# Layer 3 of a four-stage decoder: maxima products issued in pairs on two PSUM banks, two-tile value and output items, layer norm applied on ScalarE

**Trace summary.** The page is one execution under the profiler, slowest core; times in us unless marked ns, Lnnn a source line. Parts: engine busy times, 40 slices in busy tenths (PEclk is TensorE's granted clock), DMA queues, the critical chain, the costliest instruction groups (busy, mean ns, idle before and its releaser), DMA issues. The chain is left out here.

```text
span 2392.4 us, 37016 instructions
## 1 busy us (share of the span) xinstructions
PE 2100.4 (88%) x13428; PEld 1598.5 (67%) x13428; DVE 1519.5 (64%) x3321; ACT 1118.9 (47%) x1996; POOL 311.2 (13%) x410
## 2 busy tenths in 40 slices
PE   8677787999999999999936999998999998398888
PEld 7566674888888888888824454554555554277777
DVE  1666664677676776767734665765775684367777
ACT  0333332787776876867701454454554556100000
POOL 0001100000000000000011012122030020223333
PEclk9788897999999999999966899998998998688888
DMA  4111103000000000000023213122221320211110
GB/s 137 36 53 53 53 9 103 7 10 19 1 19 1 19 19 1 10 1 10 10 78 53 45 28 54 28 63 46 36 46 30 52 46 2 94 40 48 53 53 18
DMA packets 72678, 88.47 MB, mean 37 GB/s; under 512 B 15240, under 2 KB 63440, under 8 KB 72272
## 3 DMA queue, kind: packets, MB, share of 16 engines
q1 hardware_dynamic: 71392, 85.74, 14.3%
q10 hardware_dynamic: 1136, 0.73, 0.1%
HBM read 44.22 MB, written 16.78 MB: 25 GB/s over the span
## 5 line engine op out<-in xcount | busy, mean ns | idle before, releaser
L1701 DVE TENSOR_REDUCE soft_mx<-soft_bank 128x1 f32<-128x512 f32 (+3 forms) x640 | 373.5, 629 | 154.4 <-PE soft_bank L1456 116.8
L1598 ACT ACTIVATE soft_pT<-soft_psS 128x1024 f32<-128x1024 f32 (+3 forms) x384 | 303.8, 812 | 187.9 <-PE soft_psS L1488 153.4
L970 DVE TENSOR_TENSOR attn_pT<-attn_ring,attn_pT 128x512 fp32r<-128x512 f32 (+1 forms) x320 | 218.4, 683 | 134.1 <-ACT attn_pT L900 134.0
L1448 PE MATMUL soft_bank<-keep_ks,soft_qs 48*128 48x512 f32 (+3 forms) x768 | 240.5, 438 | 38.7 <-DMA keep_ks<-soft_qk 18.6
L900 ACT ACTIVATE attn_pT<-attn_ring 128x512 fp32r<-128x512 f32 (+1 forms) x320 | 194.2, 607 | 135.6 <-PE attn_ring L848 68.7
L948 DVE TENSOR_REDUCE attn_nmax<-attn_psS 128x1 f32<-128x616 f32 x256 | 203.5, 796 | 55.8 <-PE attn_psS L83 54.1
L1482 PE MATMUL soft_psS<-soft_qs,keep_ks 49*128 49x512 f32 (+3 forms) x768 | 213.2, 424 | 22.5 <-DMA soft_qs<-soft_mT 14.0
L1448 PEld LDWEIGHTS soft_bank<-keep_ks,soft_qs 48*128 48x128 f32 x768 | 111.9, 197 | 162.1 <-DVE soft_mx L1701 77.0
L890 ACT ACTIVATE attn_prob<-attn_prob,attn_rinv 128x616 f32<-128x616 f32 x256 | 203.6, 831 | 0.0
L881 ACT ACTIVATE attn_prob<-attn_psS,attn_nmax 128x616 f32<-128x616 f32 x256 | 200.2, 786 | 5.6 <-DVE attn_nmax L948 5.0
L848 PE MATMUL attn_ring<-keep_ident,attn_prob 128*128 128x128 f32 (+1 forms) x1280 | 191.2, 272 | 1.0 <-DVE attn_pT L970 0.6
(11 more groups left out here) (281 smaller groups left out, 4500.9 us busy)
## 6 DMA issues: line engine op xcount, KB each, us to landing
soft_qs<-soft_qk SPq DMA_DIRECT2D x192, 64.0 KB, 2.3
keep_ks<-soft_qk SPq DMA_DIRECT2D x192, 64.0 KB, 2.4
keep_xT<-in_xT SPq DMA_DIRECT2D x5, 1024.0 KB, 5.9
keep_xs<-in_x SPq DMA_DIRECT2D x5, 1024.0 KB, 5.2
keep_xs<-x_layer SPq DMA_DIRECT2D x5, 1024.0 KB, 6.2
keep_x1s<-x_attended SPq DMA_DIRECT2D x5, 1024.0 KB, 5.6
keep_xns<-x_layer SPq DMA_DIRECT2D x5, 1024.0 KB, 8.0
fold_x_all<-in_x SPq DMA_DIRECT2D x4, 1024.0 KB, 13.5
```

The lines of the kernel that those rows point to most:

```text
L970: nc.vector.tensor_tensor(pT[1][0:rows, g % PT_RING, :], ring[at["p", u, j] % RING][0:rows, :], pT[0][0:rows, g % PT_RING, :].bitcast(F32) ...
L1448: last = nc.tensor.matmul(ps[:, i * wd:(i + 1) * wd], qs[G % RING3][rows, z, t * P:(t + 1) * P], ks[G % RING3][rows, z, c * CHUNK:c * CHUN ...
L1598: nc.scalar.activation(pT[:, (2 * u + z) % 4, :, 0:wd], psS[z][:, :, 0:wd], ACT.Exp, scale=SCALE3).then_inc(exp_done, 1)
L1701: nc.vector.tensor_reduce(heads, bank[at[name] % RING3][:, 0:len(zs) * wd].rearrange("p (z w) -> p z w", w=wd), X, ALU.max).then_inc(dve_r ...
```

**Starting point.**

- median of 3 runs: 2402.1 us (2390.95 to 2410.24)
- profiled execution: 2394.15 us, its span 2392.4 us
- mean granted TensorE clock: 0.912
- TensorE busy (matmul): 2100.4 us, 88%
- VectorE busy: 1519.5 us, 64%
- ScalarE busy: 1118.9 us, 47%
- GpSimd busy: 311.2 us, 13%
- layer 3's attention: about 1247 to 2030 us of the span
- 1480 to 1610 us of the span: TensorE 122.51, VectorE 95.78, ScalarE 70.69, GpSimd 23.64 us of 130

**Reference program.**

```python
q_in = _apply_rope(xh, sin, cos).reshape(B, S, E); k_in = q_in; v_in = x
q = (q_in @ Wq.T + bq); k = (k_in @ Wk.T + bk); v = (v_in @ Wv.T + bv)   # 16 heads of 16
scores = jnp.einsum('bqhd,bkhd->bhqk', q, k) * scale                    # causal mask
attn = jax.nn.softmax(scores, axis=-1)
ctx = jnp.einsum('bhqk,bkhd->bqhd', attn, v).reshape(B, S, E)
attn_out = ctx @ out_proj_w.T + out_proj_b
x1 = _layer_norm(x + attn_out, ln1_w, ln1_b)
```

**Change tried.** Both halves of a fill become one item that takes two banks and issues its products alternately on the two halves of the rows; scores always go half 0, half 1. Value and output projections handle two token tiles in one bank, with one read of it. VectorE no longer applies the layer norm's mean and scale; it computes a shift, and ScalarE applies `x * rstd + shift`. The DMA queue's order of maxima and heads is swapped in every phase with `g == 2`. Both rotations of the first sequence are computed at the start, the second into `ctx`.

```diff
-            side += [(("fill", G, n, p), len(zs) * w / 0.96 + 110) for p in range(2)]
+            side.append((("fill", G, n), 2 * (len(zs) * w / 0.96 + 110)))
...
-        weight = [4 * min(CHUNK, (c + 1) * CHUNK - j * P) / 1.2 + 600 for _, c, j in mine]
+        weight = [4 * min(CHUNK, (c + 1) * CHUNK - j * P) / 1.2 + 400 for _, c, j in mine]
...
-                        if G + 2 < PHASES:
+                        if G + 2 < PHASES and g != 2:
                             load_heads(G + 2)
                         if G + 1 < PHASES:
                             load_maxima(G + 1, 0)
+                        if G + 2 < PHASES and g == 2:
+                            load_heads(G + 2)
...
-                    def fill(G, n, p):
+                    def fill(G, n):
                         t, c, wd, zs = FILLS[n]
-                        ps = take(("fill", G, n, p))
+                        ps = [take(("fill", G, n, p)) for p in range(2)]
...
                         for i, z in enumerate(zs):
-                            last = nc.tensor.matmul(ps[:, i * wd:(i + 1) * wd], qs[G % RING3][rows, z, t * P:(t + 1) * P],
-                                                    ks[G % RING3][rows, z, c * CHUNK:c * CHUNK + wd],
-                                                    start=(i == 0), stop=(not diag and i == len(zs) - 1))
+                            for p in range(2):
+                                rows = slice(HALF * p, HALF * p + 3 * D3)
+                                last = nc.tensor.matmul(ps[p][:, i * wd:(i + 1) * wd], qs[G % RING3][rows, z, t * P:(t + 1) * P],
+                                                        ks[G % RING3][rows, z, c * CHUNK:c * CHUNK + wd],
+                                                        start=(i == 0), stop=(not diag and i == len(zs) - 1))
+                                if not diag and i == len(zs) - 1:
+                                    last.then_inc(slot_ps, 1)
...
-                        both = (1 - half_of_last[0], half_of_last[0])
-                        for p in both:
+                        for p in range(2):
...
-                    def project_v(b, t):
+                    def project_v(b, tt):
...
-                    def project_out(b, t):
+                    def project_out(b, tt):
...
+                    def normalise(b, tt):
+                        act.wait_ge(shift_done, b * NT // 2 + tt + 1)
+                        for t in (2 * tt, 2 * tt + 1):
+                            x = xs[b % XS_RING3][:, t, :]
+                            nc.scalar.activation(x, x, ACT.Identity, bias=shift[:, t:t + 1], scale=rstd[:, t:t + 1]).then_inc(ln_done, 1)
...
-                    def normalise(b, t):
-                        dve.wait_ge(rstd_done, b * NT + t + 1)
-                        x = xs[b % XS_RING3]
-                        nc.vector.tensor_scalar(x[:, t, :], x[:, t, :], mv[:, t, 0:1], rstd[:, t:t + 1],
-                                                ALU.subtract, ALU.mult).then_inc(ln_done, 1)
...
-                    first_rotation(0)
+                    def shifts(b, tt):
+                        two = slice(2 * tt, 2 * tt + 2)
+                        dve.wait_ge(rstd_done, b * NT // 2 + tt + 1)
+                        nc.vector.scalar_tensor_tensor(out=shift[:, two], in0=mv[:, two, 0], scalar=-1.0, in1=rstd[:, two],
+                                                       op0=ALU.mult, op1=ALU.mult).then_inc(shift_done, 1)
+
+                    for c in range(CHUNKS):
+                        first_rotation(c)
```

More of the change, by code:

```diff
@@ L1108, in values @@
     def values(b, c):
-        return [(("x", b, c, k), 700) for k in range(CT)] + [(("v", b, t), 500) for t in range(c * TPC, (c + 1) * TPC)]
+        return [(("x", b, c, k), 700) for k in range(CT)] + [(("v", b, tt), 900) for tt in range(c * TPC // 2, (c + 1) * TPC // 2)]
     def rotated(b, c):
@@ L1118, in output @@
         side = [(("ct", b, c, k), 700) for c in chunks for k in range(CT)]
[L1119 to L1124, removed]
+        pairs = [tt for c in chunks for tt in range(c * TPC // 2, (c + 1) * TPC // 2)]
+        for i, tt in enumerate(pairs):
+            side.append((("y", b, tt), 2000))
+            if i > 0:
+                side.append((("ln", b, tt - 1), 600))
+        side.append((("ln", b, pairs[-1]), 1500))
+        return side
     def placed(side, begin):
@@ L1279, in layer3_attention @@
             stats, mv = s.sb("stats", [P, NT, 6]), s.sb("mv", [P, NT, 2])
-            veps, rstd = s.sb("veps", [P, NT]), s.sb("rstd", [P, NT])
+            veps, rstd, shift = s.sb("veps", [P, NT]), s.sb("rstd", [P, NT]), s.sb("shift", [P, NT])
             bank = [s.ps(f"bank{i}", [P, 512]) for i in range(RING3)]
@@ L1291, in layer3_attention @@
             cos_done, rope_done, xb_done = s.sem("cos_done"), s.sem("rope_done"), s.sem("xb_done")
-            st_done, veps_done, rstd_done, ln_done, aff_w, aff_b, out_st = (
-                s.sem(n) for n in ("st_done", "veps_done", "rstd_done", "ln_done", "aff_w", "aff_b", "out_st"))
+            y_done, st_done, ag_done, veps_done, rstd_done, shift_done, ln_done, aff_w, aff_b, out_st = (
+                s.sem(n) for n in ("y_done", "st_done", "ag_done", "veps_done", "rstd_done", "shift_done", "ln_done", "aff_w", "aff_b", "out_st"))
             order = attention_order3()
@@ L1299, in layer3_attention @@
             for name in order:
-                if name[0] in ("x", "v", "r", "qk", "mt", "rt", "ct", "y", "fill"):
+                if name[0] in ("x", "v", "r", "qk", "mt", "rt", "ct", "y"):
                     slots.append(name)
+                elif name[0] == "fill":
+                    slots += [(*name, p) for p in range(2)]
             acts = dves = 0
@@ L1321, in loaded, with rotated_at @@
                 return 16 * (b // XS_RING3 + (b % XS_RING3 > 0))
+            def rotated_at(b, c):
+                return ctx[:, 0:TPC, :] if (b, c) == (0, 1) else rope[:, :, :]
             def in_pairs(x):
@@ L1418, in transpose_rope @@
                         for t in range(TPC):
-                            last = nc.tensor.transpose(ps[:, t * P:(t + 1) * P], rope[:, t, k * P:(k + 1) * P], ident[:, :])
+                            last = nc.tensor.transpose(ps[:, t * P:(t + 1) * P], rotated_at(b, c)[:, t, k * P:(k + 1) * P], ident[:, :])
                         last.then_inc(slot_ps, 1)
-                    def project_v(b, t):
[L1423 to L1427, removed]
+                    def project_v(b, tt):
+                        ps = take(("v", b, tt))
+                        pe.wait_ge(dve_read, by_dve["x", b, 2 * tt // TPC, CT - 1])
+                        for i in range(2):
+                            t = (2 * tt + i) % TPC
+                            for k in range(CT):
+                                last = mm3(nc, ps[:, i * C:(i + 1) * C], [z[:, k, t * P:(t + 1) * P] for z in xT],
+                                           [z[:, k, 2 * C:3 * C] for z in W], i == 0 and k == 0, i == 1 and k == CT - 1)
                         last.then_inc(slot_ps, 1)
@@ L1451, in fill @@
                         if diag:
-                            part = ps[:, 0:len(zs) * wd].rearrange("p (z w) -> p z w", w=wd)
-                            rows = slice(HALF * p, HALF * (p + 1))
                             for half in range(2):
-                                turned = int(half != p)
-                                last = nc.tensor.matmul(part[:, :, wd - P + HALF * half:wd], identb[rows, turned, :],
-                                                        w["maskb"][rows, turned, 0:len(zs), HALF * half:P], start=False, stop=(half == 1))
@@ L1458, in fill @@
-                        last.then_inc(slot_ps, 1)
-                        half_of_last[0] = p
+                                for p in range(2):
+                                    rows, turned = slice(HALF * p, HALF * (p + 1)), int(half != p)
+                                    part = ps[p][:, 0:len(zs) * wd].rearrange("p (z w) -> p z w", w=wd)[:, :, wd - P + HALF * half:wd]
+                                    last = nc.tensor.matmul(part, identb[rows, turned, :], w["maskb"][rows, turned, 0:len(zs), HALF * half:P],
+                                                            start=False, stop=(half == 1))
+                                    if half == 1:
+                                        last.then_inc(slot_ps, 1)
@@ L1518, in transpose_ctx @@
                         last.then_inc(slot_ps, 1)
-                    def project_out(b, t):
[L1521 to L1525, removed]
+                    def project_out(b, tt):
+                        ps = take(("y", b, tt))
+                        pe.wait_ge(dve_read, by_dve["ct", b, 2 * tt // TPC, CT - 1])
+                        for i in range(2):
+                            t = 2 * tt + i
+                            for k in range(CT):
```

(58 more changed lines are left out.)

22 lines of the change are left out of this document (8 added, 14 removed).

**Predicted.** The prediction took TensorE to set the pace in layer 3's attention. Pairs -26 us, swapped transfers -12 and added bank waits +8 made -30 us, other parts counted as nothing: 2372 us, range 2345 to 2402.

**Outcome.** About level: a run takes 0.37% less time than it did.

| | before | changed |
|---|---|---|
| median of 20 runs | 2396.07 us (2388.48 to 2411.69) | 2387.26 us (2377.25 to 2405.59) |
| profiled execution, its span | 2394.15 us, 2392.4 us | 2380.18 us, 2378.4 us |
| mean granted clock of that execution | 0.912 | 0.911 |

The ratio of the times is 0.9963, 95% interval 0.9945 to 0.9981. The change is real and small: 8.8 us, where 30 us were forecast. The forecast 2372 us was counted from the first median of 2402.1 us; the median of 20 runs of the same kernel is 2396.07 us, so 6 us of the starting point were sampling.

What follows compares the result with a forecast made beforehand.

Steps and rivals of the forecast that it cites:

- a forecast gain of 26 us: Layer 3's attention: of 320 pairs issued together, an estimated 80 were split, each losing a 0.33 us slot; about 26 us back.
- TensorE sets the pace: Layer 3's attention: TensorE bounds the time, as the page has it busy nine tenths there and VectorE less.
- a partner on the other half of the rows is free: TensorE in layer 3's attention: a score pair on both row halves and a lone maxima product each hold it 0.43 us.
- the 0.33 us a slot: Layer 3's attention: TensorE time taken as lost for each of an estimated 80 split pairs of maxima products.
- The added waits: 8 us forecast: Layer 3's attention: pairs take two of three banks, VectorE reads them in turn, 683 ns each; 8 us added for more waits.
- strongest way to the other side: Pairs less split than thought, 320 each waiting 0.15 us for a second bank: +48 against 20 gained, 2430 us; slower by over 1%: 0.08.
- The swap: 12 us forecast: Every third phase: loading maxima ahead of heads removes most of TensorE's 14.0 us wait for that transfer; 12 us counted.
- The other parts: nothing forecast: Two-tile items, norm passes off VectorE and first rotations: counted as nothing beyond making up for ScalarE's waits on the new shift.

**Why the prediction was wrong.**

**The main cause.** The forecast was a gain of 30 us to 2372 us; the kernel gained 8.8 us. The whole gain is the swapped order of two transfers: with that alone the kernel took 2374.9 us, 21 us less than before. Issuing the maxima products in pairs gave nothing: added to the swap it made 2377.9 us, and put alone into the kernel before it cost 0.6%, 2410.7 us. The other parts then took about 9 us back (2377.9 to 2387.3 us). Added in this order they make -21, +3 and +9 us; in another order the shares differ, as the last paragraph of this section shows. The measured 2387.3 us lies inside the forecast's range of 2345 to 2402 us, which is owed in part to luck: the pairs fell short by 21 us and the other parts by 9, while the swap brought 9 us more than counted and the kernel before turned out 6 us faster than the median that the forecast started from. The gain of the swap stands clear of the noise; the 3 us do not, and the 9 us only just. Over the same 5888 matmuls of the attention, in one profiled execution of each kernel, the same steps read 801.6 us before, 781.5 with the swap, 784.5 with pairs added, 793.5 with the whole change.

**The pairs: a forecast gain of 26 us that is not there.** This step failed, and with it the sentence that it rests on, that TensorE sets the pace. It was right that a partner on the other half of the rows is free (0.43 us for a lone product, 0.43 us for a pair), and TensorE's busy time did fall, over the same matmuls even by 52.1 us where 26 were forecast (the 0.33 us a slot in that sum stands in no row). The error was to take this saving for time of the kernel because TensorE was busy nine tenths of the stretch. Between the kernels with the swap, without and with pairs, its wait for VectorE's reads of the banks rose by 68.6 us, from 8.1 to 76.7 us, while the time moved by 3 us. A lone product that is under way while the next bank is still being read hides that wait in the busy share. That VectorE's reads help to set the pace is shown by the kernel before itself: with each read cut to half the columns it was 24.7 us faster, though its matmuls had waited openly for these reads for only 8.0 us. When the two banks of a pair were waited for one after the other instead of together, the wait fell from 79.7 to 13.1 us, the busy time rose by 52.3 us, and the median stayed, 2386.1 against 2387.3 us. Gain and added waits together were forecast at -18 us (-26 and +8); measured were +3 us beside the swap and +13 us without it.

**The added waits: 8 us forecast, about 70 us measured.** The prediction saw the mechanism, two of three banks taken at once and two reads of 683 ns in a row, and had 77.0 us of waits of the weight loads in hand. It called them mostly hidden and so mis-sized the term. In the changed kernel they were 147.3 us, and the open waits of the matmuls rose from 8.0 to 79.7 us. The forecast's strongest way to the other side, 0.15 us of waiting for each of 320 pairs, was nearer to the waits: 48 us, and measured were 0.21 us a pair (68.6 us over 320, swap in). Its 2430 us did not come, and its condition, that fewer products were split than thought, did not hold: the busy time fell by twice what was forecast, and gain and wait largely cancel.

**The swap: 12 us forecast, 21 us measured.** The step holds, and was sized too small. The wait went from 14.0 to 1.9 us. In the stretch from 1340 to 2020 us the granted clock rose from 0.95 to 0.96 with it, and over the runs the median clock from 0.910 to 0.914. The runs of one kernel lie on a line of about 1.9 us for each 0.001 of mean clock, so by this account some 7 to 8 of the 21 us go with the clock and the rest with the wait.

**The other parts: nothing forecast, about 9 us of cost measured.** VectorE did lose the passes of 753 ns, but nothing waited for them, and ScalarE got a wait of 13.2 us for the shift, ahead of exponentials that TensorE needs. The median clock was 0.913 with swap and pairs and 0.9065 in the whole change; at about 1.9 us for each 0.001 that is 12 us, enough to cover the 9 us. In the traces 7.0 of the 9 us are longer busy time for the same matmuls, at a clock of 0.90 instead of 0.92 in the attention. What lowered the clock stays open; no run isolated it. That the new pauses did is a guess. The Trainium skill, page "TensorE: Matmul & The Clock Gate", section "A second HAM failure mode: psum-queue depth-cycling", describes a kernel that cycles through PSUM banks, pauses often between groups of matmuls, and has its clock go down and up between them. One pair of clocks here agrees, from 1340 to 2020 us 0.96 without ScalarE's new wait and 0.94 with it; others do not. Pairs added 68.6 us of waits beside the swap and left the clock of the attention at 0.92, and taking the two banks of a pair one after the other removed 66.6 us of waits and lowered it from 0.90 to 0.88.

**What VectorE's reads are worth.** Reads of half the columns (414 instead of 680 ns) made the kernel before 24.7 us faster and the changed one 37 us. That is more than all the pairing, in a stretch that was taken to be TensorE's. With short reads the changed kernel was 23 us ahead of the kernel before, against 8.8 us with whole ones. How much of that the pairs bring cannot be told: the swap alone is worth 21 us with whole reads, the other parts cost about 9, and four runs of each kernel leave about 12 us either way.

**What stays open.** Which of the two-tile items, the norm on ScalarE and the early rotations costs the 9 us was not run. With single products the same parts cost 26 us (2401.4 us, with 600 as the cost that the work list gives each quad, against 2374.9 us), and with the change's own 400 the kernel took 2413.2 us. So the pairs are worth something inside this change, 12 us (2401.4 to 2389.0, weight 600) to 26 us (2413.2 to 2387.3, weight 400), and no gain was seen outside it; why single products suffer more from the other parts is not settled. Read at a clock of 0.908, all four kernels with the other parts and full reads, save the one that takes its second bank late, lie at 2385 to 2388 us, beside 2386 us for the swap alone.

**What to carry to other kernels.**

An engine that is busy nine tenths of the time can still be paced by another: here the same 5888 matmuls showed 708.9 us of busy time in a stretch of 781.5 us, and 656.9 us in one of 784.5. Before counting saved matmul time as gained, look at the waits of the weight loads, and ask whether the reader of the banks would let the next product start earlier; a kernel with shortened reads answers that in one run. And when several small changes go in together, run the cheapest alone first: here an exchange of two transfers in the DMA queue, found in a wait of 4 us that came three times, was worth more than the whole change.

**What the hardware showed that was not expected.**

The same kernel, run after run, gets a different mean clock for TensorE, and the time follows it: the changed kernel took 2377.25 us at 0.911 and 2405.59 us at 0.899, about 2 us for each 0.001. Kernels that did the same work in differently placed pieces had median clocks from 0.894 to 0.914. That spread goes with up to 38 us of median time (2413.2 against 2374.9 us), more than any part of this change was meant to bring. Neither fewer waits nor more busy time predicts it: with single products the clock was the highest with the swap alone (0.914, waits for the reads 8.1 us) and the lowest with the rest of the change (0.894, waits 2.8 us). A score pair took 0.50 us at a granted clock of 1.00, the full 2.4 GHz, and 0.80 us right after two pauses of 1.29 and 1.04 us, where the granted clock fell from 1.00 (1736 to 1738 us) to 0.55 (1738 to 1740 us), nearly the lower level of 1.2 GHz.
